# A second attention with half-bank copies, a new order of the turns, turns written out, and both of its borders rearranged

**Profiler page.** One profiled execution on the slowest core, in us unless ns is written; L12 is line 12 of the kernel. 1 busy time (PEld: TensorE's weight loads), 2 busy tenths in 40 slices (PEclk: granted clock), 3 DMA queues, 4 the chain that ended last, 5 costly groups with the idle time before them and its releaser, 6 DMA issues. The chain is left out here.

```text
span 1929.1 us, 75204 instructions
## 1 busy us (share of the span) xinstructions
PE 1759.5 (91%) x24428; PEld 1579.5 (82%) x24429; DVE 1418.3 (74%) x3947; ACT 1437.1 (74%) x4036; POOL 1025.4 (53%) x1891
## 2 busy tenths in 40 slices
PE   2999999999999999699999999999379999999992
PEld 2899999999999999478888888877268999999992
DVE  5788888888888887588888888898565555555551
ACT  2777777777777777388888888888567777777781
POOL 4444444444444442137777777777624455555552
PEclk7999999999999999799999999999689999999996
DMA  4111111111111110501121111111244434443345
GB/s 115 30 25 27 29 24 24 24 27 29 25 24 24 27 29 7 124 7 53 56 72 64 37 35 39 35 37 38 74 118 62 63 58 58 61 61 59 59 61 148
DMA packets 89821, 94.99 MB, mean 49 GB/s; under 512 B 21133, under 2 KB 80763, under 8 KB 89599
## 3 DMA queue, kind: packets, MB, share of 16 engines
q0 software_dynamic: 35808, 45.77, 13.1%
q1 hardware_dynamic: 53823, 44.29, 8.6%
q10 hardware_dynamic: 64, 3.15, 0.5%
HBM read 58.18 MB, written 41.28 MB: 52 GB/s over the span
## 5 line engine op out<-in xcount | busy, mean ns | idle before, releaser
L1873 POOL DMA_INDIRECT total<-y_out,dest x142 | 228.4, 1608 | 242.3 <-DVE y_out L1973 176.0
L1948 DVE TENSOR_TENSOR h_lo<-hf,h_hi 128x256 f16<-128x256 f32 x426 | 174.0, 423 | 157.8 <-ACT h_hi L1904 155.3
L1994 PE MATMUL banks<-c_xt,h_all 128*128 128x256 f16 x2130 | 281.7, 275 | 3.3 <-ACT hf L1910 1.9
L1910 ACT ACTIVATE hf<-banks,b 128x256 f32<-128x256 f32 x426 | 202.2, 475 | 101.5 <-PE banks L1994 43.6
L404 ACT ACTIVATE prob<-banks,low 128x128 f32<-128x128 f32 x768 | 220.3, 382 | 36.0 <-DVE low L539 36.0
L1994 PEld LDWEIGHTS banks<-c_xt,h_all 128*128 x2130 | 205.0, 99 | 23.9 <-issue 4.2
L1994 PE MATMUL banks<-w_hi,h_hi 128*128 x852 | 210.9, 248 | 2.3 <-issue 0.9
L1994 PE MATMUL banks<-w_lo,h_hi 128*128 x852 | 210.4, 247 | 0.0
L1994 PE MATMUL banks<-w_hi,h_lo 128*128 x852 | 210.4, 247 | 0.0
L1131 ACT ACTIVATE u_prob<-banks,u_low 128x128 f32<-128x128 f32 x768 | 205.8, 416 | 0.3 <-DVE u_low L1276 0.3
L625 PE MATMUL banks<-xt_hi,w_qk_a_hi 128*128 128x128 f16 x768 | 169.4, 221 | 4.1 <-DVE xt_c L527 4.1
(11 more groups left out here) (324 smaller groups left out, 6651.2 us busy)
## 6 DMA issues: line engine op xcount, KB each, us to landing
u_stage<-x_queue SPq DMA_DIRECT2D x71, 197.0 KB
total<-h_all SPq DMA_DIRECT2D x64, 96.0 KB
raw_w<-in_L_ffn_w SPq DMA_DIRECT2D x8, 576.0 KB, 12.4
raw_w<-in_L_ffn_w SPq DMA_DIRECT2D x11, 384.0 KB, 10.6
raw_w<-in_L_ffn_w SPq DMA_DIRECT2D x22, 192.0 KB, 11.0
total<-y_out,dest POOLq DMA_INDIRECT x142, 3.5
x_queue<-u_rows,u_slot_now POOLq DMA_INDIRECT x128, 2.7
x_queue<-padding SPq DMA_DIRECT2D x8, 197.0 KB, 4.2
```

The source lines that it names most:

```text
L1873: nc.gpsimd.indirect_dma_start(out=route.total, out_offset=bass.IndirectOffsetOnAxis(ap=dest[u][:, a:a + 1].bitcast(U32), axis=0), in_=y_o ...
L1910: nc.scalar.activation(hf[c][:], bank_h[(HC * u + c) % DEPTH][:, 0:TILE], ACT.Gelu, bias=mix.b1[:, bass.ds(expert[u] * HC + c, 1)], scale= ...
L1948: nc.vector.tensor_tensor(h_lo[c][:], hf[c][:], h_hi[c][:], ALU.subtract).then_inc(h_lo_ready, 1)
L1994: return nc.tensor.matmul(dst, lhsT, rhs, start=start, stop=stop, **k)
```

**Timings so far.**

| | before |
|---|---|
| time, median of 3 | 1928.78 us |
| profiled execution, its own time | 1930.94 us |
| profiled execution, span | 1929.1 us |
| TensorE busy (matmul), share of the span | 1759.5 us, 91% |
| VectorE / ScalarE / GpSimd busy | 1418.3 / 1437.1 / 1025.4 us |
| mean granted TensorE clock | 0.966 of full speed |

**Task.**

```python
def _attention(x, qkv_w, qkv_b, proj_w, proj_b):            # 12 heads of 16
    qkv = (x @ qkv_w + qkv_b).reshape(B, N, 3, HEADS, hd).transpose(2, 0, 3, 1, 4)
    q, k, v = (qkv[0], qkv[1], qkv[2])
    attn = softmax(einsum('bhnd,bhmd->bhnm', q, k) * hd ** (-0.5), axis=-1)
    o = einsum('bhnm,bhmd->bhnd', attn, v).transpose(0, 2, 1, 3).reshape(B, N, C)
    return o @ proj_w + proj_b

def _moe_mlp(xn, gate_w, w1, b1, w2, b2):                    # 8 experts, top 2, hidden 768
    logits = xn @ gate_w
    top_logits, top_idx = top_k(logits, 2)
    gates = zeros((T, 8)).at[arange(T)[:, None], top_idx].set(softmax(top_logits))
    h = gelu(einsum('td,edh->teh', xn, w1) + b1)
    y = einsum('teh,ehd->ted', h, w2) + b2
    return einsum('ted,te->td', y, gates)

h = tok(x, ...)                                              # 64 sequences x 128 tokens x 192
h = h + first_attention(layernorm(h))                        # 12 heads of 64
x = layernorm(h)
x = x + _attention(_layer_norm(x, ln1_g, ln1_b), ...)        # the second attention
xn = _layer_norm(x, ln2_g, ln2_b).reshape(B * N, C)
return h + x + _moe_mlp(xn, ...).reshape(B, N, C)
```

**Patch.** In the second attention the minima of bank pair 1 and the high copy and low difference of bank pair 0 are taken in two halves, and all four engines get a new order of their steps, with some steps moved by one sequence. The turns of GpSimd, ScalarE and VectorE are written out but for one loop of at most a few turns. At the stage's start the two bias rows of the projections are made in one instruction over 33 partitions, and the lower halves of the weights and the bias rows become steps of VectorE's first turns. At its end the eight pads of the queues are shared between SyncE's and ScalarE's queues, the first rows wait for two pads only, one expert's weights instead of two are loaded and get their lower halves, three instead of five get their upper halves ahead of the experts, and the Gelu table is asked for in the stage before.

```diff
-        for r in (64, 96):
-            sp.dma_start(self.qk_b[r:r + 1, :], A["qk_dup_b"]).then_inc(done, 16)
+        sp.dma_start(self.qk_b[64:97, :], A["qk_dup_b"].partition_broadcast(33)).then_inc(done, 16)
...
@@ -962,18 +963,14 @@
             with sp.Fori(0, n_seq) as t:
                 sp.wait_ge(h_ready, t + 1)
                 sp.dma_start(route.total[bass.ds(P * t, P), :], h_all[:, seq(t)]).then_inc(mix.total_set, 16)
-            table.pad_queues(sp, route, mix)
+            table.pad_queues(sp, route, mix, range(N_EXP // 2))
             for u in range(4):
                 sp.wait_ge(queued[u], 8 * n_seq)
-            sp.wait_ge(table.padded[0], 16)
-            sp.wait_ge(table.padded[1], 16 * (N_EXP - 1))
+            sp.wait_ge(table.padded[0], 16 * table.FIRST_PADS)
             sp.wait_ge(table.table_ready, 3)
-            sp.wait_ge(weights_ready, 1)
+            sp.wait_ge(split_step, SPLIT)
             for j in range(2):
                 table.load_rows(sp, route, j, j)
-            for e in range(mix.EARLY):
-                sp.wait_ge(mix.lo_ready, 3 * e + 3)
-                mix.load(sp, A, mix.STAGES + e)
 
         @block.gpsimd
...
             pool.wait_ge(given.loaded, given.LOADS)
-            pool.wait_ge(tokens_ready, 2)
+            pool.wait_ge(tokens_ready, 1)
             pool.wait_ge(consts_ready, CONSTS)
 
             def turn(run):
+                run(take_slots, 8)
+                run(one_hot, 6)
+                run(count_up, 8)
+                run(either, 6)
+                run(add_x1, 5)
+                run(places, 7)
+                run(gap_of, 6)
+                run(enqueue, 8)
+                run(second_scale, 4)
                 run(first_scale, 0)
-                run(second_scale, 4)
-                run(take_slots, 7)
                 run(take_token, 7)
                 run(expert_numbers, 5)
-                run(count_up, 7)
-                run(one_hot, 5)
-                run(places, 6)
-                run(either, 5)
-                run(add_x1, 4)
-                run(gap_of, 5)
-                run(enqueue, 7)
-
-            pipeline(pool, n_seq, turn, AHEAD + 2, 4)
+
+            pipeline(pool, n_seq, turn, n_seq - 13, 4)
...
             def exps(t, u, x, j):
-                act.wait_ge(low_ready[j], t + 1)
+                act.wait_ge(low_ready[j], 2 * t + 2 - x if j == 1 else t + 1)
...
 
+            def pt_high_half(t, u, x):
+                act.wait_ge(pt_filled[0][x], t + 1)
+                wait(act, heads_done[0], t)
+                nc.scalar.copy(pt_hi[0][:, x, :], bank_st[0][:, x, 0:HALF]).then_inc(pt_hi_ready[0], 1)
...
                 nc.scalar.activation(rows[u][:, SECOND], gap[:], ACT.Exp, scale=1.0 / W_SCALE).then_inc(e2_ready, 1)
 
-            act.wait_ge(weights_ready, 1)
+            act.wait_ge(zeroed, ZEROED)
 
             def turn(run):
+                run(exps, 2, 0, 0)
                 run(pt_high, 2, 1)
                 run(counts, 6)
-                run(pt_high, 2, 0)
+                run(pt_high_half, 2, 1)
+                run(pt_high_half, 2, 0)
                 run(take_q, 1)
-                run(z_high, 0)
                 run(take_k, 1)
                 run(z2_high, 4)
+                run(z_high, 0)
                 run(v_high, 1)
                 run(second_exp, 6)
                 run(take_ot, 3)
                 run(take_xm, 4)
+                run(exps, 1, 1, 1)
                 run(take_xt, 0)
                 run(exps, 1, 0, 1)
-                run(exps, 1, 1, 1)
-                run(exps, 1, 0, 0)
                 run(exps, 1, 1, 0)
 
-            pipeline(act, n_seq, turn, AHEAD + 2, 4)
+            pipeline(act, n_seq, turn, n_seq - 13, 4)
             act.wait_ge(mix.total_set, 16 * (n_seq + TILE // P))
-            for e in range(mix.STAGES):
+            for e in range(mix.EARLY_HIGH):
                 mix.split_high(nc, act, e)
+            table.pad_queues(act, route, mix, range(N_EXP // 2, N_EXP))
+            nc.scalar.activation(mix.warm[:], half_pow[:], ACT.Gelu)
...
-
-
-            dve.wait_ge(bv_made, 1)
-            nc.vector.tensor_tensor(bv[:, 0:1], bank_e[:, 0:1], given.bv[:, 0:1], ALU.add).then_inc(bv_ready, 1)
-            nc.vector.tensor_tensor(bv[0:DB, 1:2], bank_e[0:DB, 1:2], given.bv[0:DB, 1:2], ALU.add).then_inc(bv_ready, 1)
-            dve.wait_ge(bias_made, 1)
-            for r in (64, 96):
+            nc.vector.tensor_scalar(tokens[:], given.token_rows[:], 0.5, -float(TILE), ALU.mult, ALU.add).then_inc(tokens_ready, 1)
+            dve.wait_ge(zeroed, ZEROED)
+            nc.vector.memset(stats1[0][:], 0.0).then_inc(begun, 1)
+            dve.wait_ge(begun, 1)
+
+            def lower_halves(s, u):
+                if not isinstance(s, int) or s > 0:
+                    return
+                n_hi = 0
+                for w, st, gain in ((w_qk, given.qk, gain1), (w_v, given.v, gain1), (w_g, given.g, gain2)):
+                    for i, (lo, hi, n) in enumerate(((w.a_lo, w.a_hi, P), (w.b_lo, w.b_hi, P if w is w_g else DB))):
+                        n_hi += 1
+                        dve.wait_ge(hi_ready, n_hi)
+                        nc.vector.scalar_tensor_tensor(lo[0:n, :], st[0:n, i, :], gain[0:n, i:i + 1], hi[0:n, :],
+                                                       ALU.mult, ALU.subtract).then_inc(split_step, 1)
+
+            def bias_rows(s, u):
+                if not isinstance(s, int) or s > 0:
+                    return
+                dve.wait_ge(bv_made, 1)
+                nc.vector.tensor_tensor(bv[:, 0:1], bank_e[:, 0:1], given.bv[:, 0:1], ALU.add).then_inc(bv_ready, 1)
+                nc.vector.tensor_tensor(bv[0:DB, 1:2], bank_e[0:DB, 1:2], given.bv[0:DB, 1:2], ALU.add).then_inc(bv_ready, 1)
+                dve.wait_ge(bias_made, 1)
                 for i in range(2):
                     c = slice(i * HALF, (i + 1) * HALF)
-                    nc.vector.tensor_tensor(given.qk_b[r:r + 1, c], bank_w[i][r:r + 1, 0:HALF], given.qk_b[r:r + 1, c], ALU.add
+                    nc.vector.tensor_tensor(given.qk_b[64:97, c], bank_st[0][64:97, i, 0:HALF], given.qk_b[64:97, c], ALU.add
                                             ).then_inc(split_step, 1)
-            for r in (0, 32):
-                nc.vector.tensor_scalar(bg[r:r + 1, :], bank_o[r:r + 1, 0:N_EXP], W_SCALE, None, ALU.mult).then_inc(split_step, 1)
-            dve.wait_ge(split_step, 6)
-            for r in (64, 96):
-                nc.vector.tensor_scalar(bqk_hi[r:r + 1, :], given.qk_b[r:r + 1, :], W_SCALE, None, ALU.mult).then_inc(split_step, 1)
-            for r in (0, 32):
-                nc.vector.tensor_copy(bg_hi[r:r + 1, :], bg[r:r + 1, :]).then_inc(split_step, 1)
-            dve.wait_ge(split_step, 10)
-            nc.vector.tensor_copy(w_qk.b_lo[64:65, :], bqk_hi[64:65, :]).then_inc(split_step, 1)
-            nc.vector.scalar_tensor_tensor(w_qk.b_lo[96:97, :], given.qk_b[96:97, :], W_SCALE, bqk_hi[96:97, :], ALU.mult,
-                                           ALU.subtract).then_inc(split_step, 1)
-            nc.vector.tensor_copy(bias_g[0:1, :], bg_hi[0:1, :]).then_inc(split_step, 1)
-            nc.vector.tensor_tensor(bias_g[32:33, :], bg[32:33, :], bg_hi[32:33, :], ALU.subtract).then_inc(split_step, 1)
-
-            n_hi = 0
-            for w, st, gain in ((w_qk, given.qk, gain1), (w_v, given.v, gain1), (w_g, given.g, gain2)):
-                for i, (lo, hi, n) in enumerate(((w.a_lo, w.a_hi, P), (w.b_lo, w.b_hi, P if w is w_g else DB))):
-                    n_hi += 1
-                    dve.wait_ge(hi_ready, n_hi)
-                    nc.vector.scalar_tensor_tensor(lo[0:n, :], st[0:n, i, :], gain[0:n, i:i + 1], hi[0:n, :],
-                                                   ALU.mult, ALU.subtract).then_inc(split_step, 1)
-            dve.wait_ge(out_bias_made, 1)
-            nc.vector.tensor_tensor(w_p[64:65, 1, :], bank_o[64:65, 0:D], given.p_b[64:65, :], ALU.add).then_inc(split_step, 1)
-            nc.vector.tensor_scalar(tokens[:], given.token_rows[:], 0.5, -float(TILE), ALU.mult, ALU.add).then_inc(tokens_ready, 1)
-            dve.wait_ge(zeroed, len(zeros) + len(ones))
-            dve.wait_ge(mix.consts_loaded, mix.CONSTS)
-            nc.vector.tensor_scalar(mix.padding[:, :, D], mix.rest[:], 0.5, float(route.tokens), ALU.mult, ALU.add).then_inc(tokens_ready, 1)
-            dve.wait_ge(split_step, 21)
-            nc.vector.memset(stats1[0][:], 0.0).then_inc(weights_ready, 1)
-            dve.wait_ge(weights_ready, 1)
-
+                nc.vector.tensor_scalar(bg[:], bank_o[0:33, 0:N_EXP], W_SCALE, None, ALU.mult).then_inc(split_step, 1)
+                dve.wait_ge(split_step, 9)
+                nc.vector.tensor_scalar(bqk_hi[64:97, :], given.qk_b[64:97, :], W_SCALE, None, ALU.mult).then_inc(split_step, 1)
+                nc.vector.tensor_copy(bg_hi[:], bg[:]).then_inc(split_step, 1)
+                dve.wait_ge(split_step, 11)
```

(176 more changed lines are left out.)

**After the run.** The edit saved 1.4% of the run time.

The changed kernel takes 1903.15 us, the median of 4 runs (1900.54 to 1904.88); the kernel before took 1929.99 us beside it on the same chip (4 runs, 1927.04 to 1931.93). The ratio is 0.9861 with a 95% interval of 0.9842 to 0.9880: 26.8 us or 1.4% faster. The profiled execution's span fell from 1929.1 to 1899.8 us, 29.3 us.

What follows compares the result with a forecast made beforehand. The prediction took the second attention as a pipeline with no single limiting engine and TensorE's 8.15 us a turn as floor. Gains of 9 (start), 9 (turns) and 7 (end) sum to 25 us, giving 1904 us, range 1886 to 1922.

Steps and rivals of the forecast that it cites:

- The start: Start of the second attention: bias rows in one instruction, fewer matmuls ahead, z prepared meanwhile; first projection at about 799, 9 us gained.
- The turns: Second attention's 64 sequences: new order and half banks gain 0.15 us a turn, about 9 us over the stage.
- I give it nothing: Writing out ScalarE's, VectorE's and GpSimd's turns takes address work away, but was counted as no gain.
- slack of 0.48 us: Second attention: the part of an 8.63 us turn above TensorE's own 8.15 us, of which 0.15 was taken as gain.
- The half banks: Halved reduction, copy and subtraction: an instruction more each on two engines, 0.1 to 0.2 us a turn, but earlier starts.
- TensorE's own 8.15 us a turn is the floor: Second attention: a turn cannot get shorter than TensorE's own work in it, 8.15 us.
- The end: Border before the experts: barrier near 1398, 10 us earlier, with 3 us given back as weight halves move into the experts' ramp.
- The other side: Second attention: added instructions make VectorE and ScalarE the limit, a turn grows 0.35 us, time about 1935 us; slower had chance 0.07.

**Why the prediction was right, and where its reasons were not.**

The main cause of the outcome is three gains of like size, which add up: 9.1 us at the start of the second attention, 9.3 us over 63 of its turns and 9.6 us between its last output and the first expert tile. They are 28.0 of the 29.3 us by which the profiled span fell (1929.1 to 1899.8), and the time fell by 26.8 us (1929.99 to 1903.15). The prediction was 25 us, as 9 for the start, 9 for the turns and 10 less 3 for the end, and 1904 us.

- **The start, predicted 9 us: right, and for its reason.** The first projection came 12.5 us after the stage's first matmul instead of 22.3. Making the two bias rows in one instruction gave 2.0 of these 9.8 us (5.8 us of bias work on VectorE became 3.8), moving the lower halves and the first normalised tile out from behind them about 7.5 (9.05 us from the bias rows' end to the projection became 1.6). The bias rows still gate it: TensorE waits 3.19 us for the last of them. This is read from the two traces alone. No kernel with only the old start was run; one with the old turns and both new borders kept 17 us of the gain, and the end alone is worth 9.8, which leaves about 7 for the start, each uncertain by 3 us or more.
- **The turns, predicted 0.15 us each: right in size, and the reason was only part of it.** A turn went from 8.56 to 8.41 us. The waits that the new order was aimed at did shrink (ScalarE's for the transposed rows from 37.6 to 16.0 us in 400, TensorE's for the copied counts from 13.2 to none in the list). But the prediction gave the whole gain to order and half banks and nothing to writing the turns out. With the same order and half banks, but the three engines' turns in loops again, the turn took 8.58 us and the time 1912.15 us: the whole 9.3 us were gone. With the old order and whole bank pairs, written out, it took 8.57 us (1912.58 us). So order and halves without the written-out form give nothing, and the written-out form without them gives nothing. The step that failed is "I give it nothing": its worth was nothing in the old order and about 10 us in the new one. That 0.15 us came out is luck in part: it was taken out of a slack of 0.48 us without being worked out, and the run shows that its own two causes would have given none of it.
- **The slack itself was overstated.** The prediction counted 51 turns in 440 us, 8.63 us each, and 8.15 us of TensorE's work in each; by the normalised outputs a turn took 8.56 us, with 8.09 of TensorE's work (207.86 of 220 us).
- **Why written-out turns matter in the new order.** Before, GpSimd stood idle 28.7 us in 400 ahead of the logits' gap, waiting for ScalarE (17.7) and VectorE (10.8), and a delay of its own could vanish in that; after the change this wait is gone. Its turn now runs through but for two short gaps ahead of the queue's stores and a round trip over VectorE (rstd, second normalisation, first moments, next first scale), which leaves it idle for 0.67 us each time. With GpSimd alone in a loop the turn was 8.51 us, that is 6.0 of the 10.4 us that all three loops cost in 63 turns, and the trace shows 0.40 us of idle time at the seam of the loop, once in four turns, which lengthens the turn in full (8.81 us over the seam, 8.39 to 8.44 written out). The other 4.4 us are not located: ScalarE's and VectorE's loops were not run alone. Nor did any run change the number of turns in a round of the loop, which would tell the seam from the register work inside it.
- **The half banks, predicted as a small cost with a small gain: both undersized.** In the new order, whole bank pairs gave 9.00 us a turn and 1941.05 us, 0.6% slower than the kernel before. The prediction had 0.1 to 0.2 us for an instruction more on each of two engines; VectorE got two more, and they cost 0.29 us a turn (reductions of 0.548 us twice for one of 0.945, differences of 0.547 twice for one of 0.953). The halves still hold off 0.59 us. Not all of that need be the halves: VectorE's low rows took 0.538 us in the kernel with whole pairs instead of 0.218, the meeting with GpSimd named below. Half banks in the old order were not tried, nor the half minima without the half copies.
- **"TensorE's own 8.15 us a turn is the floor": a floor, but not what the turn rests on.** TensorE is 95.5% busy after the change (210.07 of 220 us), and waits 0.3 to 0.5 us a turn for exponentials. The evidence is for rings through several engines that lie close together: putting the first moments one place earlier on VectorE took most of GpSimd's 0.67 us of idle time away and made the turn longer, 8.62 us (1916.32 us). Which single ring sets the 8.41 us is not settled; the ring through GpSimd is not the only one at that level.
- **The end, predicted 10 us less 3 given back: the 10 right, the 3 oversized.** The barrier came 10.9 us earlier after the last output, the first expert tile 9.6 us. Of the 10.9 us, 5.9 lie between the pads and the rows' loads, where two queues share the pads and two are waited for instead of eight, and 5.1 between those loads and the barrier, where the prediction left one expert's weight loads and the kernel has none. First to last expert tile took 470.4 us before and 469.3 after. With the old border alone put back the time was 9.8 us longer (0.51%) and the tiles took 470.3 us. The weight halves that moved behind the barrier cost 1.3 us net before the first tile (ScalarE splits one expert there, 2.7 us, where it loaded the Gelu table before, 1.4), and nothing that can be seen later.
- **The other side, 1935 us, because VectorE and ScalarE become the limit:** they rose to 199.23 and 202.50 us busy of 220, and the turn still got shorter. Yet two of the runs show that a slower kernel was near: with the same borders, the new order without half banks lost all the gain and 11 us more, and one step moved by one place lost 10.4 us of it.

The worth of the three parts was predicted within 3 us each. Two errors of the reasoning (writing out worth nothing, half banks worth little) did not show in the sum because the change carried both together.

**What to carry to other kernels.**

When four engines are all about 80% busy or more in a software pipeline, an order of steps, the size of the pieces and the way the loop is written are one setting, not three: here the loops put back cost 10 us, whole pieces in the new order 38 us, and order and pieces undone together 10 us, where the whole gain of the turns was 9.3. Look which engine's instruction stream runs without a real wait, for a delay inside it, such as a gap at the seam of its loop, then lengthens the turn, and check after any move which instructions of other engines the moved one now runs beside. At a border between stages, count what is issued or waited for in a row ahead of the barrier; here the pads on two queues, a wait for two of them instead of eight, and the weights' loads moved behind the barrier brought it 10.9 us forward, and 9.6 of them reached the first expert tile.

**What the hardware showed that was not expected.**

A VectorE subtraction of two SBUF tiles (128x64) takes 0.218 us on average in the changed kernel and ran to 0.61 us when a GpSimd addition of 128x192 had started 0.11 us before it; it ended 0.08 us after the GpSimd addition did. In the kernel with whole bank pairs it averaged 0.538 us. The GpSimd addition took 0.64 us in that meeting, where its median in the changed kernel is 0.584. In the changed kernel it runs beside minima that VectorE reads from PSUM, which keep their 0.55 us. The Trainium skill, "SBUF — State Buffer", section "Who interferes with whom", states that a VectorE instruction with two SBUF inputs contends with a GpSimd instruction that reads SBUF, and that one with at most one SBUF input does not, outside the modes that use two ports; these traces agree with it.

GpSimd's idle time before each first scale is 0.67 us in most turns of the changed kernel (32.7 us in 48) and of the kernel with GpSimd alone in a loop (31.8 in 47), somewhat more with all three in loops (36.1 in 47). It spans the rest of the round trip of rstd: two VectorE instructions, of 0.38 and 0.17 us, and the way there and back. In a hardware loop of four turns GpSimd stood idle for 0.40 us at the seam from the last turn of one round to the first of the next, in 11 of 47 turns.
